# Group mean in the blur bank, and the second Sobel ahead of it, in the first batch of a convolution and blur kernel

**Trace summary.** How to read it: one execution, slowest core, us unless ns; L and a number is a source line. 1 busy time by engine, 2 the same in 40 slices (tenths; PEclk the granted TensorE clock), 3 DMA queues, 4 the chain that set the end, 5 groups by cost and what they waited for, 6 DMA issues and landing times.

```text
span 13832.9 us, 261615 instructions
## 1 busy us (share of the span) xinstructions
PE 11633.0 (84%) x55136; PEld 9571.3 (69%) x55136; DVE 11643.1 (84%) x18775; ACT 5884.0 (43%) x10913; POOL 9026.2 (65%) x9767
## 2 busy tenths in 40 slices
PE   4769979798997979889797998979799797979955
PEld 3657767676776767767676776767677676767744
DVE  3239979798997979889798998979899897989978
ACT  2334434344443444444443444444344344444411
POOL 1117767576775767667676776767577676757766
PEclk8879989899998989999898999989899898989966
DMA  6556666566665666566666666666666666665610
GB/s 178 151 143 184 184 167 186 163 184 168 186 184 164 187 167 184 158 188 185 167 184 167 186 169 179 183 169 186 165 184 181 170 184 168 183 167 159 163 30 29
DMA packets 3172525, 2311.13 MB, mean 167 GB/s; under 512 B 136784, under 2 KB 2911952, under 8 KB 3172304
## 3 DMA queue, kind: packets, MB, share of 16 engines
q1 hardware_dynamic: 3172432, 2310.29, 60.3%
HBM read 2010.04 MB, written 427.66 MB: 176 GB/s over the span
## 4 chain that ended last, share of the span: by engine, by line
PE 45%; DVE 19%; issue 12%; SPq 11%; DMA 5%; ACT 3%; POOL 2%; DVEq 1%; ACTq 0%; POOLq 0%
PE ps_conv L700 30%; PE ps_edge L687 9%; DVE ps_blur L838 4%; SPq L276 3%; DMA halo_rows<-x_parts 3%; DVE result L848 3%; ACT images L579 2%; DVE b_parts L827 2%; SPq L304 2%; PE ps_blur L675 2%; DVE y_parts L892 2%; DVE minus_var L873 2%; PE ps_conv L705 2%; DVE y_bias L887 2%; DMA halo<-halo_rows 1%
## 5 line engine op out<-in xcount | busy, mean ns | idle before, releaser
L700 PE MATMUL ps_conv<-x_parts,taps 128*128 128x512 f32 x21504 | 5373.2, 405 | 545.5 <-ACT images L579 458.6
L700 PEld LDWEIGHTS ps_conv<-x_parts,taps 128*128 128x128 f32 x21504 | 4107.0, 193 | 1619.4 <-issue 543.2
L423 POOL TENSOR_TENSOR pair_sum<-images 128x512 f32 (+1 forms) x3072 | 3211.6, 1060 | 1606.5 <-DVE ps_b L823 1183.6
L427 POOL TENSOR_TENSOR pair_sum<-pair_sum,gauss 128x512 f32<-128x512 f32 x3072 | 3943.4, 1292 | 42.7
L687 PE MATMUL ps_edge<-y_parts,band 128*128 128x512 f32 x10400 | 2788.1, 416 | 455.5 <-issue 224.1
L675 PE MATMUL ps_blur<-b_parts,band 128*128 128x512 f32 x6144 | 2524.5, 411 | 358.4 <-DVE b_parts L827 345.6
L687 PEld LDWEIGHTS ps_edge<-y_parts,band 128*128 128x128 f32 x10400 | 1971.3, 198 | 909.9 <-issue 435.7
L823 DVE TENSOR_TENSOR ps_b<-ps_b,pair_sum 128x512 f32<-128x512 f32 x3072 | 2136.1, 695 | 224.1 <-POOL pair_sum L427 149.8
L838 DVE TENSOR_TENSOR ps_blur<-ps_blur,gauss 128x512 f32<-128x512 f32 x3072 | 2072.7, 688 | 212.4 <-PE ps_blur L677 211.0
L542 ACT ACTIVATE junk<-ps_conv,shift 128x512 f32<-128x512 f32 x1024 | 706.2, 690 | 3206.2 <-PE ps_conv L705 3205.2
L676 PE MATMUL ps_blur<-b_parts,band 128*128 128x256 f32 x6144 | 1765.3, 287 | 0.0
(11 more groups left out here) (121 smaller groups left out, 10706.5 us busy)
## 6 DMA issues: line engine op xcount, KB each, us to landing
taps<-tap_table SPq DMA_DIRECT2D x1024, 896.0 KB, 7.6
x_raw<-in_x SPq DMA_DIRECT2D x1024, 256.0 KB, 3.5
out<-result SPq DMA_DIRECT2D x1024, 256.0 KB, 2.9
halo<-halo_rows SPq DMA_DIRECT2D x1024, 170.0 KB
tap_beyond<-tap_table SPq DMA_DIRECT2D x576, 224.0 KB, 5.0
taps<-tap_beyond SPq DMA_DIRECT2D x1024, 126.0 KB
x_stream<-in_x SPq DMA_DIRECT2D x496, 256.0 KB, 3.5
seam<-in_x SPq DMA_DIRECT2D x496, 256.0 KB, 5.5
```

The lines of the kernel that those rows point to most:

```text
L423: pool.tensor_tensor(pair_sum[:, d - 1], slot(i, u, -d), slot(i, u, d), ALU.add).then_inc(sums, 1)
L427: pool.tensor_tensor(pair_sum[:, d - 1], pair_sum[:, d - 1], gauss[:, d], ALU.mult).then_inc(weighted, 1)
L700: nc.tensor.matmul(ps_conv[:, u], taps[:, u, tp * K + d], x_parts[:, u, xp, :, d:d + W], start=(j == 0 and d == 0), stop=False)
```

**Timings so far.**

| | us |
|---|---|
| median of 3 | 13819.64 (13808.85 to 13833.31) |
| the profiled execution | 13835.04 |
| its span | 13832.9 |
| PE busy | 11633.0 (84%) |
| DVE busy | 11643.1 (84%) |
| POOL busy | 9026.2 (65%) |
| ACT busy | 5884.0 (43%) |

**Computes.**

```python
# layer 0: depthwise 7x7 convolution, its taps from a small MLP over the pooled image
x = x + _L0_conv_ref(_gn(x), w1, b1, w2, b2)
# layer 1: blur whose width is set by the edges of the image
x = x + _L1_conv_ref(_gn(x))

def _gn(v, G=32, eps=1e-5):            # one group is two channels
    g = v.reshape(B_, G, C_ // G, H_, W_)
    m = jnp.mean(g, axis=(2, 3, 4), keepdims=True)
    s = jnp.var(g, axis=(2, 3, 4), keepdims=True)
    return ((g - m) / jnp.sqrt(s + eps)).reshape(v.shape)

def _L1_conv_ref(x):
    gx = _depthwise3x3(x, _SOBEL_X)
    gy = _depthwise3x3(x, _SOBEL_Y)
    edge = (gx ** 2 + gy ** 2).mean(axis=1, keepdims=True)
    emin, emax = edge.min(...), edge.max(...)
    edge = (edge - emin) / (emax + 1e-06)
    sigma = SIGMA_MIN + (SIGMA_MAX - SIGMA_MIN) * edge
    g = jnp.exp(-offs ** 2 / (2.0 * sigma[..., None] ** 2))   # 7 offsets
    g = g / g.sum(axis=-1, keepdims=True)
    ...                                # blur along W, then along H, with g
```

**Patch.** In the batch without blurs the group mean goes to `ps_b`, ScalarE reads it there, and on TensorE the second Sobel of the pair before is issued ahead of the mean. The mean then waits for ScalarE's reading of the last mean instead of for the edge bank, and the Sobel waits for the moments of the pair before instead of those of this pair. Where blurs run, order and banks are as before.

```diff
+        ps_mean_alone = ps_b.rearrange("p t w -> p (t w)")[:, 0:2]
         ps_mean = ps_edge[:, 0].rearrange("p t w -> p (t w)")[:, 0:2]
...
-            def move_moments(n):
+            def move_moments(n, back):
                 need(act, chain, CHAIN * n)
                 need(act, scales, SCALES * n)
                 act.wait_ge(mean_mm, n + 1)
-                nc.scalar.activation(moments[:, :], ps_mean, ACT.Copy).then_inc(moments_out, 1)
+                nc.scalar.activation(moments[:, :], ps_mean if back else ps_mean_alone, ACT.Copy).then_inc(moments_out, 1)
...
-            def group_mean(n, behind):
+            def group_mean(n, behind, back):
                 pe.wait_ge(summed, 4 * n + 4)
-                need(pe, edge_add, 2 * n - 1 if behind else 2 * n)
+                if back:
+                    need(pe, edge_add, 2 * n - 1 if behind else 2 * n)
+                else:
+                    need(pe, moments_out, n)
                 for u in range(2):
-                    last = nc.tensor.matmul(ps_mean, mean_of[:, :], x1_sums[:, u], start=(u == 0), stop=(u == 1))
+                    last = nc.tensor.matmul(ps_mean if back else ps_mean_alone, mean_of[:, :], x1_sums[:, u], start=(u == 0), stop=(u == 1))
                 last.then_inc(mean_mm, 1)
...
                     if back:
                         vertical(b)
+                    if front and behind and not back:
+                        sobel(m - 1, 1, n)
                     if front:
-                        group_mean(n, behind)
-                        if behind:
-                            sobel(m - 1, 1, n + 1)
+                        group_mean(n, behind, back)
+                    if front and behind and back:
+                        sobel(m - 1, 1, n + 1)
                     if back:
                         vertical(b + 1)
```

More of the change, by code:

```diff
@@ L609, in body @@
                     if front:
-                        move_moments(n)
+                        move_moments(n, back)
                         if ahead:
```

**Estimate beforehand.** First-batch pairs were taken as bound by a chain of waits through TensorE, ScalarE, VectorE and GpSimd, about 24.3 us each. 31 times 1.8 to 2.0 us gave 56 to 62 us off 13819.6: 13762 us, between 13738 and 13797.

**Effect.** New time over old: 0.9965, so close to no change.

The changed kernel takes 13766.94 us (median, 13750.92 to 13780.7) against 13815.24 us (13801.62 to 13833.31) for the kernel before, seven runs each: ratio 0.9965, 95% interval 0.9954 to 0.9977. That is 48 us less, within 32 to 64 us by the interval. Forecast were 13762 us and 58 us less against the three runs known then.

What follows compares the result with a forecast made beforehand.

Steps and rivals of the forecast that it cites:

- The Sobel fills the wait for the sums: First batch, TensorE: second Sobel starts right behind the convolution, takes 2.50 us instead of 4.11; mean 0.1 to 0.3 us later.
- VectorE's split of the first normalised image then sets when ScalarE writes the image: First batch: split ends about 486.0, image written about 486.1 instead of 488.12, convolution near 487.0; 2.0 us less per pair.
- The longer idle stretch costs clock: TensorE before the next first convolution: idle 4.7 us instead of 2.5 may lengthen its slow beginning; 0.2 us taken off.
- The inputs of the convolution, halo and taps, come early enough: First batch, next pair's first convolution: halo and taps have several us of slack.
- The way to no gain: Next convolution mostly at low clock, 2 us or more longer per pair; kernel about 13825 us; within 0.2% chance 0.07.
- The sum: First batch, 31 pairs at 1.8 to 2.0 us less each: 56 to 62 us of 13819.6.

**Why the prediction was right.**

The main cause: in the first batch, where no blurs fill TensorE, the second Sobel of a pair used to stand behind a wait of 2.23 us for ScalarE's sums and ran mostly at the low clock (4.11 us at a mean granted clock of 0.58) on the path to the next pair. Now it runs at the high clock (2.50 us at 1.00) inside that wait and is off the path. A pair of channels takes 22.75 us instead of 24.61, so 31 pairs give 58 us; the whole kernel got 48 us faster (ratio 0.9965, 0.9954 to 0.9977).

- **The Sobel fills the wait for the sums: right.** It was put at 2.50 us and the group mean, which needs the sums, 0.1 to 0.3 us later. It took 2.50 us in all 31 pairs, and TensorE did not idle before the mean. The mean began 2.23 us after the end of the second convolution in both kernels (456.51 to 458.74 after), so not even the 0.1 us was lost.
- **VectorE's split of the first normalised image then sets when ScalarE writes the image, and so when the next pair's first convolution may start: right.** ScalarE's wait of 0.91 us ahead of the write is put down to the split, and ScalarE's square of the edges had ended at 462.42, ahead of the write at 463.33. The convolution starts 7.74 us behind the last one instead of 9.87: 2.1 us, forecast were 2.0. Over all pairs it is about 2.2, as some of the old Sobels took 4.6 us instead of 4.1.
- **The longer idle stretch costs clock: right in kind, mis-sized.** The stretch was forecast at 4.7 us and is 4.91; 0.2 us were taken off for each pair, and the first convolutions grew by 0.32 us on the mean (6.92 to 7.24). They are slow because of the idle stretch in front of them: with that stretch filled by nineteen matmuls whose result nobody reads, they took 5.1 to 5.2 us (granted clock 1.00 over one of them, 0.67 over one in the changed kernel), and the kernel came to a ratio of 0.9923 to the kernel before.
- **The inputs of the convolution, halo and taps, come early enough: right for this change.** TensorE waited for neither between 160 and 850 us. There was little room beyond that: with the idle stretch filled, the last matmuls of the convolution waited for the halo, 14.0 us in all.
- **The way to no gain did not come.** It wanted a first convolution that is slower by 2 us or more in each pair; it was 0.32.
- **The sum** was 56 to 62 us. In the two profiled executions the first batch is 59.6 us shorter, and everything behind it, which the change does not touch, 9 us shorter; the medians differ by 48 us. Whether the difference of some 10 us between 59.6 and 48 is more than scatter is not settled: the seven runs of each kernel spread over 30 us, and the interval reaches to 64 us.

How much of the gain is the clock and how much the overlap was not asked by the prediction, and the runs answer it. In the old order with nine idle-filling matmuls in the wait for the sums, the Sobel still stood on the path but took 2.58 us at a granted clock of 1.00, and the passage to the next pair took 8.35 us instead of 9.87; the change brings it to 7.74. So the clock alone can give 1.52 of the 2.13 us; only 0.61 us need the Sobel off the path. It is not more because the wait for VectorE's split takes over there. That run was also faster as a whole than the change made the kernel (ratio to the kernel before 0.9937, 0.992 to 0.9953, against 0.9965, 0.9954 to 0.9977; a pair took 21.97 us against 22.75): it kept the first convolutions at 5.85 us on the mean, while the change collects all idle time in one stretch in front of them and slows them to 7.24. The mean in the other bank, with the Sobel still behind it, gave nothing (ratio 1.0, 0.9991 to 1.001). The new order with the mean left in the bank that it shares with the Sobel's result cost 0.21%, for the mean then waited 2.63 us until the edges were read out of it.

**What to carry to other kernels.**

Work moved into a wait of TensorE can pay twice: it leaves the path, and it runs at the high clock. Look at what the same instructions take behind work and behind a wait (here 2.50 and 4.11 us), and count that difference too. Here even matmuls that nobody reads, put into the wait, made the kernel 83 us faster. When idle time is gathered into one place, price the instructions behind it again. A reorder may need a buffer of its own to pay: here the bank was worth nothing without the order, and the order less than nothing without the bank.

**What the runs showed of the hardware.**

- A wait of 2.23 us, with the mean's small matmuls and 0.38 us of issue behind it, stood before 30 of the second Sobels in the kernel before, and they took 3.85 to 4.61 us instead of 2.50. The one at 482.39 us had a mean granted clock of 0.58 over its 4.11 us, so it ran for the most part at TensorE's level of 1.2 GHz; the one in the changed kernel had 1.00, the level of 2.4 GHz. The same idle 2.55 us in front of the convolution gave both a fast one (5.17 us) and a slow one (6.69 us) when the wait of 2.2 us before the mean had been filled, and always a slow one (6.6 to 7.8 us) when it had not. So the length of the last gap alone does not tell the clock; what the engine did before that counts as well. The Trainium skill ("TensorE: Matmul & The Clock Gate", "HAM oscillation — how this bites in real kernels") describes idle waits that drop the array to its low level again and again, once in each turn of a loop. The traces agree: a mean granted clock of 0.83 between the first convolutions of pairs 2 and 32 before, 0.87 after, and 5.2 instead of 7.2 us for a first convolution once the wait was filled.
- In the changed kernel the first convolutions went in threes, about 7.4, 7.8 and 6.6 us, although all waits before them were alike. Why was not tried.
- VectorE's `y_bias`, two numbers in each partition, takes 1.16 us, while the like `y_shift` takes 0.22. GpSimd's split of x (1.31 us) begins 0.18 us before it and ends with it. In the last pair of the batch no such split runs beside it, and `y_bias` takes 0.23 us; the write of the image then begins 1.20 us after the end of GpSimd's `y_rstd` instead of 2.19. The Trainium skill ("SBUF — State Buffer", "Who interferes with whom") says that a VectorE instruction in a two-port mode, which `tensor_scalar` can enter, and a GpSimd instruction contend for one pair of ports, and the second waits until the first has ended; the times fit. No run moved the split, though it lies on the chain that now sets the write of the image: by these two pairs that is worth at most an estimated 1 us for each.
